# Experts in two groups, six batches beside the last batch's chain and two behind it

**Profiler page.** How to read it: one execution, slowest core, us unless ns; L and a number is a source line. 1 busy time by engine, 2 the same in 40 slices (tenths; PEclk the granted TensorE clock), 3 DMA queues, 4 the chain that set the end, 5 groups by cost and what they waited for, 6 DMA issues and landing times. The chain is left out here.

```text
span 347.7 us, 7344 instructions
## 1 busy us (share of the span) xinstructions
PE 310.0 (89%) x2573; PEld 267.0 (77%) x2573; DVE 210.9 (61%) x520; ACT 237.3 (68%) x880; POOL 115.3 (33%) x116
## 2 busy tenths in 40 slices
PE   0598999999999999999999999999998866469796
PEld 0466878898888889898989898888977755359795
DVE  1335558876786778577865986585478236311664
ACT  3319787886987879688968887887778542436121
POOL 4026553253533333342335242534243322020000
PEclk9999999999999999999999999999999896669999
DMA  5960000000000000000000000000006500000034
GB/s 158 367 211 2 1 2 3 1 2 0 2 3 2 2 2 1 2 2 1 3 2 0 3 0 2 2 2 2 0 3 137 108 0 3 0 1 2 0 104 139
DMA packets 10005, 11.07 MB, mean 32 GB/s; under 512 B 720, under 2 KB 9104, under 8 KB 9968
## 3 DMA queue, kind: packets, MB, share of 16 engines
q1 hardware_dynamic: 9201, 9.68, 9.7%
q10 hardware_dynamic: 560, 0.53, 0.6%
q0 software_dynamic: 208, 0.40, 0.3%
HBM read 8.51 MB, written 2.10 MB: 31 GB/s over the span
## 5 line engine op out<-in xcount | busy, mean ns | idle before, releaser
L259 POOL TENSOR_TENSOR prob<-prob,prob_rec 128x480 f32<-128x480 f32 x64 | 64.1, 1011 | 147.9 <-DVE prob_rec L633 147.9
L378 ACT ACTIVATE prob<-scores_ps,neg_max 128x120 f32<-128x120 f32 x256 | 88.3, 379 | 3.1 <-DVE neg_max L622 3.0
L378 ACT ACTIVATION_READ_ACCUMULATOR prob<-scores_ps,neg_max 128x1 f32 x256 | 57.8, 226 | 0.0
L622 DVE TENSOR_REDUCE neg_max<-scores_ps 128x8 f32<-128x960 f32 x32 | 36.9, 1153 | 25.8 <-PE scores_ps L902 25.6
L339 ACT ACTIVATE attn_h<-attn_ps 128x512 fp32r<-128x512 f32 x32 | 19.1, 597 | 32.9 <-PE attn_ps L924 32.9
L838 PE MATMUL y_ps<-wo_h,attn_h 128*128 128x256 f32 x128 | 37.1, 290 | 4.9 <-DVE attn_l L566 4.8
L339 ACT ACTIVATE probT<-probT_ps 120x512 f32<-120x512 f32 x64 | 38.3, 599 | 4.4 <-PE probT_ps L913 4.4
L913 PE MATMUL probT_ps<-ident,prob 128*120 128x128 f32 x256 | 40.5, 281 | 0.0
L838 PE MATMUL proj_ps<-xT_h,wq_h 128*128 128x256 f32 x128 | 39.4, 307 | 0.8 <-ACT k_t L339 0.8
L902 PEld LDWEIGHTS scores_ps<-k_t,q_t 64*128 64x128 f32 x512 | 31.9, 191 | 9.0 <-issue 8.0
L902 PE MATMUL scores_ps<-k_t,q_t 64*128 64x120 f32 x512 | 37.9, 289 | 1.0 <-ACT prob L378 1.0
(11 more groups left out here) (150 smaller groups left out, 697.3 us busy)
## 6 DMA issues: line engine op xcount, KB each, us to landing
out_dram<-out_t SPq DMA_DIRECT2D x8, 256.0 KB, 2.1
x_all<-in_x_dram SPq DMA_DIRECT2D x1, 1536.0 KB, 15.9
slot_in<-in_L_xattn_Wo_dram SPq DMA_DIRECT2D x1, 1024.0 KB, 17.9
w_t<-in_L_ffn_w_dram SPq DMA_DIRECT2D x1, 1024.0 KB
x_all<-in_x_dram SPq DMA_DIRECT2D x2, 256.0 KB, 8.0
slot_in<-in_L_xattn_Wq_dram ACTq DMA_DIRECT2D x1, 512.0 KB, 10.5
wk<-in_L_xattn_Wk_dram SPq DMA_DIRECT2D x1, 512.0 KB, 10.8
wv<-in_L_xattn_Wv_dram SPq DMA_DIRECT2D x1, 512.0 KB, 12.1
```

The source lines that it names most:

```text
L259: nc.gpsimd.tensor_tensor(pr, pr, prob_rec[:, i % 2, u, :, :].unsqueeze(3).broadcast_to([P, 2, NT, M]), ALU.mult).then_inc(prob_ready, 1)
L378: last = nc.scalar.activation(prob[:, i % 2, u, h, t, :], scores_ps[:, h, j:j + M], ACT.Exp, bias=neg_max[:, i % 2, h, u, t:t + 1], accum_ ...
L622: V.tensor_reduce(neg_max[:, i % 2, :, :, :].rearrange("p h u t -> p h (u t)"), scores_ps[:, :, 0:4 * M].rearrange("p h (j m) -> p h j m", ...
```

**Timings so far.**

| | value |
|---|---|
| median of 3 runs | 348.86 us |
| profiled execution, its own time | 349.5 us |
| its span | 347.7 us |
| mean granted TensorE clock | 0.966 |
| PE busy | 310.0 us (89%) |
| PEld (weight loads) busy | 267.0 us (77%) |
| ScalarE (ACT) busy | 237.3 us (68%) |
| VectorE (DVE) busy | 210.9 us (61%) |
| GpSimd (POOL) busy | 115.3 us (33%) |

**Reference program.**

```python
x = x + tanh(g_xattn) * xattn(layernorm(x), ctx)     # q, k, v, softmax, @ Wo + bo
xn = layernorm(x) * gamma + beta
logits = einsum('bnd,des->bnes', l2norm(xn) * scale, l2norm(mu, axis=0))
dispatch = softmax(logits, axis=1)                   # over the 256 tokens
combine = softmax(logits.reshape(B, N, E * S))       # over the 256 slots
slot_in = einsum('bnd,bnes->besd', xn, dispatch)
h = gelu(einsum('besd,edh->besh', slot_in, w1) + b1)
slot_out = einsum('besh,ehd->besd', h, w2) + b2
x = x + tanh(g_ffn) * einsum('besd,bnes->bnd', slot_out, combine)
```

**Change tried.** The experts are split in group A (batches 0 to 5) and group B (batches 6 and 7). `hidden(0)` and `hidden(1)` of group A are issued in the last turn of the loop, and their second layer, additions, transposes and combinations of batches 0 to 4 are placed between the steps of the last batch's chain; group B follows the last `slot_in_copy`. Two experts share the 128 partitions: experts 2j and 2j+1 write the upper and lower 64 rows of one hidden tile, and their second layer reads 64 rows each. The output bias is no longer a 65th row; VectorE adds it on the way from PSUM to `soA`/`soB`. The weights w1 and w2 have their own place and are loaded early; the row of ones on GpSimd is gone. Gelu stands in ScalarE's order twice, with logarithms and exponentials of the last batch between.

```diff
@@ storage and banks
+    GB = 2
+    GA = B - GB
+    EP = E // 2
-        hid_ps = (mix_ps[0], mix_ps[1], probT_ps, attn_ps)
-        so_ps = (proj_ps, y_ps, mix_ps[0], mix_ps[1])
-        back_ps = (probT_ps, attn_ps)
+        hid_ps = (mix_ps[0], mix_ps[1], attn_ps, y_ps)
+        so_ps = ((proj_ps, probT_ps), mix_ps)
+        back_ps = (attn_ps, y_ps)
...
-            w2_t = sb(experts, "w2_t", [H + 1, E, D])
-            hidT = sb(experts, "hidT", [H + 1, E, S, B])
-            soT = sb(experts, "soT", [P, DC, E, S, B])
+            hidA = sb(experts, "hidA", [P, EP, GA * S])
+            hidB = sb(experts, "hidB", [P, EP, GB * S])
+            soA = sb(experts, "soA", [P, DC, GA, E, S])
+            soB = sb(experts, "soB", [P, DC, GB, E, S])
@@ block.sync
-            sp.wait_ge(q_done, ND)
-            sp.wait_ge(k_done, ND // 2)
-            sp.wait_ge(v_done, ND // 2)
+            sp.wait_ge(mul_ready, 1)
             sp.dma_start(w1_t[:, :, :, :], w1.rearrange("e (c p) h -> p e c h", p=P)).then_inc(exp_loaded, 16)
-            sp.dma_start(w2_t[0:H, :, :], w2.rearrange("e h d -> h e d")).then_inc(exp_loaded, 16)
-            sp.dma_start(w2_t[H:H + 1, :, :], b2.rearrange("(o e) d -> o e d", o=1)).then_inc(exp_loaded, 16)
+            sp.dma_start(w2_t[:, :, :], w2.rearrange("(k two) h d -> (two h) k d", two=2)).then_inc(exp_loaded, 16)
@@ block.gpsimd
-            nc.gpsimd.memset(hidT[H:H + 1, :, :, :], 1.0).then_inc(ones_ready, 1)
@@ block.scalar, in the loop
                     exps(i + 1, 0)
+                if b == B - 1 and d == 2:
+                    slot_in_copy(b - 2)
+                if i < ND - 1:
                     exps(i + 1, 1)
+                if i == ND - 1:
+                    disp_exp(B - 2)
+                    comb_exp(B - 2)
@@ block.scalar, behind the loop
+            def gelus(k, hid):
                 act.wait_ge(hid_done, k + 1)
+                g = k % 2
+                n = hid.shape[2]
+                for j in range(EP // 2):
+                    last = nc.scalar.activation(hid[:, g * EP // 2 + j, :], hid_ps[k][:, j * n:(j + 1) * n], ACT.Gelu,
+                                                bias=biasT[:, g * EP // 2 + j:g * EP // 2 + j + 1])
                 last.then_inc(hid_ready, 1)
...
+            gelus(0, hidA)
+            gelus(1, hidA)
+            attn_high(ND - 1)
+            disp_high(B - 2)
+            guess2(B - 1)
+            slot_in_copy(B - 2)
+            combT_high(B - 2)
+            xn2T_high(B - 1)
+            square_sums(B - 1)
+            so_high(0)
+            guess3(B - 1)
+            so_high(1)
             logits_scaled(B - 1)
+            so_high(2)
             disp_exp(B - 1)
             comb_exp(B - 1)
+            so_high(3)
+            so_high(4)
             disp_high(B - 1)
+            so_high(5)
+            slot_in_copy(B - 1)
+            gelus(2, hidB)
+            gelus(3, hidB)
             combT_high(B - 1)
+            so_high(6)
+            so_high(7)
@@ block.vector
+            def so_bias(k, so):
+                c = k % DC
+                g = k // DC % 2
+                for h in range(2):
+                    dve.wait_ge(so_done, k + 1)
+                    e = slice(g * EP + h, (g + 1) * EP, 2)
+                    bias = biasT[:, EP + c * E + g * EP + h:EP + c * E + (g + 1) * EP:2]
+                    nb = so.shape[2]
+                    last = V.tensor_tensor(so[:, c, :, e, :].rearrange("p b e s -> p e b s"),
+                                           so_ps[k % 2][h][:, 0:EP // 2 * nb * S].rearrange("p (e b s) -> p e b s", b=nb, s=S),
+                                           bias.unsqueeze(2).unsqueeze(3).broadcast_to([P, EP // 2, nb, S]), ALU.add)
+                last.then_inc(so_ready, 1)
...
+            attn_low(ND - 1)
+            so_bias(0, soA)
+            so_bias(1, soA)
+            x1_add(B - 1)
+            x1_stats(B - 1)
+            disp_low(B - 2)
+            x1_gamma(B - 1)
+            x1_hat(B - 1)
+            so_bias(2, soA)
+            combT_low(B - 2)
+            so_bias(3, soA)
+            xn2T_low(B - 1)
+            guard_norm(B - 1)
+            xn2_high(B - 1)
+            so_low(0)
+            token_scale(B - 1)
+            so_low(1)
+            mix_out(0)
...
@@ block.tensor
+            def hidden(k, first, nb):
+                n = nb * S
+                for j in range(EP // 2):
+                    for h in range(2):
+                        e = k % 2 * EP + 2 * j + h
+                        for c in range(DC):
+                            last = nc.tensor.matmul(hid_ps[k][h * H:(h + 1) * H, j * n:(j + 1) * n], w1_t[:, e, c, :],
+                                                    slot_in[:, c, first:first + nb, e, :], start=c == 0, stop=c == DC - 1)
+                last.then_inc(hid_done, 1)
+
+            def outputs(k, hid):
+                c = k % DC
+                g = k // DC % 2
+                n = hid.shape[2]
+                pe.wait_ge(hid_ready, k // DC + 1)
+                wait(pe, so_ready, k - 1)
+                for j in range(EP // 2):
+                    for h in range(2):
+                        w = slice(h * H, (h + 1) * H)
+                        last = nc.tensor.matmul(so_ps[k % 2][h][:, j * n:(j + 1) * n],
+                                                w2_t[w, g * EP // 2 + j, c * P:(c + 1) * P],
+                                                hid[w, g * EP // 2 + j, :], start=True, stop=True)
+                last.then_inc(so_done, 1)
...
+                if i == ND - 2:
+                    pe.wait_ge(xn2Tl_ready, B - 1)
+                    slot_inputs(B - 3)
+                if i == ND - 1:
+                    pe.wait_ge(exp_loaded, 32)
+                    pe.wait_ge(slotin_ready, GA)
+                    pe.wait_ge(exp_done, 2 * ND)
+                    hidden(0, 0, GA)
+                    hidden(1, 0, GA)
...
+            attend(ND - 1)
+            pe.wait_ge(probT_ready, 2 * ND)
+            pe.wait_ge(v_ready, ND // 2)
+            outputs(0, hidA)
+            pe.wait_ge(hid_ready, 2)
+            outputs(1, hidA)
+            output_projection(ND - 1)
+            transpose_disp(B - 2)
+            outputs(2, hidA)
             slot_inputs(B - 2)
             transpose_comb(B - 2)
+            outputs(3, hidA)
             transpose_xn2(B - 1)
+            pe.wait_ge(attnl_ready, ND)
+            transpose_back(0)
             logits(B - 1)
+            pe.wait_ge(x1_ready, B)
+            transpose_back(1)
+            combine(0)
             transpose_logits(B - 1)
+            transpose_back(2)
+            combine(1)
+            transpose_back(3)
+            combine(2)
             transpose_disp(B - 1)
+            transpose_back(4)
+            combine(3)
+            slot_inputs(B - 1)
+            transpose_back(5)
+            combine(4)
             transpose_comb(B - 1)
+            pe.wait_ge(sol_ready, GA)
+            hidden(2, GA, GB)
+            hidden(3, GA, GB)
+            combine(5)
+            outputs(4, hidB)
+            pe.wait_ge(out_ready, GA)
+            outputs(5, hidB)
+            outputs(6, hidB)
+            outputs(7, hidB)
+            transpose_back(6)
+            transpose_back(7)
+            combine(6)
+            combine(7)
```

More of the change, by code:

```diff
@@ L44, in flamingo_layer @@
     ND = B * DUOS
+    GB = 2
+    GA = B - GB
+    EP = E // 2
+    assert 2 * H == P and 8 * E // 2 * GA <= 512
     with ExitStack() as top:
@@ L94, in flamingo_layer @@
         ident = sb(top, "ident", [P, P])
-        b1_in = sb(top, "b1_in", [E, H])
-        b1T = sb(top, "b1T", [H, E])
+        b1_in = sb(top, "b1_in", [EP, P])
+        b2_in = sb(top, "b2_in", [E, D])
+        biasT = sb(top, "biasT", [P, EP + DC * E])
+        w1_t = sb(top, "w1_t", [P, E, DC, H])
+        w2_t = sb(top, "w2_t", [P, EP, D])
         gates = sb(top, "gates", [P, 2])
@@ L137, in flamingo_layer @@
             mu_raw, mu_sq = comb, logit
-            mu_nt = sb(attention, "mu_nt", [P, 5, ES])
+            mu_nt = w2_t[:, 0:5, :]
             ones = sb(attention, "ones", [P, P])
         with ExitStack() as experts:
-            w1_t = sb(experts, "w1_t", [P, E, DC, H])
-            w2_t = sb(experts, "w2_t", [H + 1, E, D])
-            hidT = sb(experts, "hidT", [H + 1, E, S, B])
-            soT = sb(experts, "soT", [P, DC, E, S, B])
+            hidA = sb(experts, "hidA", [P, EP, GA * S])
+            hidB = sb(experts, "hidB", [P, EP, GB * S])
+            soA = sb(experts, "soA", [P, DC, GA, E, S])
+            soB = sb(experts, "soB", [P, DC, GB, E, S])
             so_h = sb(experts, "so_h", [P, MR, EC, D], F32R)
@@ L159, in flamingo_layer @@
         muguess_ready, murn_ready, muunit_ready = sem("muguess_ready"), sem("murn_ready"), sem("muunit_ready")
-        b1T_done, b1T_ready = sem("b1T_done"), sem("b1T_ready")
+        biasT_done, biasT_ready = sem("biasT_done"), sem("biasT_ready")
```

(98 more changed lines are left out.)

**Outcome.** Faster: a run takes 3.2% less time than it did.

The changed kernel takes 339.41 us (median of 4 runs, 337.65 to 342.88), the kernel before 349.03 us (median of 4 runs beside it). The ratio is 0.968, 95% interval 0.964 to 0.973. The profiled execution took 337.65 us, the shortest of the four; its span is 335.8 us and its mean granted TensorE clock 0.985.

A forecast was written before the change was run, and what follows sets the result against it. The prediction took PE as full in the steady part and the tail as bound by the latency of the last batch's chain. Its terms, -16 + 5 + 8 - 4 = -7 us, gave 341.5 us, range 334 to 348.5.

The forecast's parts named there:

- The end becomes 16 us shorter: Behind the last slot-input copy: with only two batches left, about 17 us remain of 33.1, so 16 us leave.
- Five microseconds more before the last output projection's result: In PE's order before the last output projection: six batches' first layer (5.4 us) with second-layer work adds 5 us.
- The chain of the last batch grows by 8 us of inserted work and gets 4 us back from the clock: Last batch's chain, 290 to 312 us: moved work delays it 8 us; denser matmuls keep the clock higher, returning about 4.
- Two further table loads: ScalarE in the last batch's chain: two more function table loads of 1.28 us, counted within the +8 us delay.
- The way to the other side: Last batch's chain: inserted evictions, combinations and table reloads grow it 20 us instead of 9, ending at 353 us; slower 0.10.

**Why the prediction was right, and which of its steps was off.**

The gain has two causes that work together. Expert work of six batches, which stood behind the last batch's chain of small steps (from its attention's residual to the copy of its slot inputs), now stands beside it, and the matmuls of two experts overlap, so that the moved work is short enough to fit there. In the profiled executions the stretch from the copy of the last slot inputs to the last output shrank from 33.1 to 17.0 us, and the path up to that copy grew by only 3.0 us, counted from the residual of the seventh batch, which stands ahead of the change. Each cause alone gave about a third of the gain: with the pairing and nothing moved the ratio to the kernel before was 0.990, with the move kept and most of the overlap taken away 0.988, with both 0.968. The granted clock alone, kept at 1.00 in the chain by unused transposes, gave 0.990 with an interval up to 1.000.

The prediction said 341.5 us with a range of 334 to 348.5, and 339.41 us came out. It added up a net of -7 us (-16 + 5 + 8 - 4). In the profiled executions the end gave -16.0, the way to the last output projection +1.2 and the chain +1.8, together -13.0 us. The medians are 9.6 us apart: 1.2 us of the difference were lost ahead of the change, and most of the rest is that the profiled execution of the changed kernel was the shortest of its four. So the number came out closer than the steps did, and part of that is luck.

**The end becomes 16 us shorter: it did, by 16.0 us.** This term was right only in its sum. The first layer of the last two batches was taken as 3.9 us and took 2.0, because the matmuls of two experts that share the partitions overlap. A gelu of 1.2 us was counted as exposed and ran beside the combination of batch 5. Against these, the last two combinations were taken as 3.1 us and took 5.5, because the granted clock had fallen to its lower level, half of full speed (0.53 on average from 327 to 333 us), and 0.75 us passed between the copy and the first layer. With PE kept busy in the 3 us ahead of the combinations, the same 24 matmuls took 2.9 us in the profiled execution at clock 1.00.

**Five microseconds more before the last output projection's result: it was 1.2 us.** This is the step that was furthest off. Between the residuals of the seventh and of the last batch the kernel before needed 30.4 us and the changed one 31.7. The residual itself came 2.4 us later (287.36 to 289.75), but 1.2 of these were there before the change could act. The forecast scaled the first layer with the batches, 7.2 x 6/8 = 5.4 us, as if the matmuls still ran one after the other. They took 2.84 us. With the matmuls of one half of the partitions all issued before those of the other half, the starts inside one half were 82 to 83 ns apart (5.3 us for 64), all 64 spread over 4.4 us instead of 2.7, and that stretch grew to 35.7 us, 5.2 over the kernel before, part of it at a clock of 0.50. The kernel then took 345.78 us.

So the overlap was worth 1.0% with nothing moved and 2.0% with the move. The two parts alone, 1.0% and 1.2%, add up to less than the 3.2% of both, but only by about the width of the intervals, so that they help each other is likely and not shown beyond doubt. That work without overlap fills the chain so far that it delays it is what the profile suggests (the chain took 29.4 us instead of 26.4), but the clock was also lower in that profile. At equal mean clock (0.984 and 0.985) the two kernels were still 5.5 us apart of the 6.4 between their medians, in one run each.

The Trainium skill, "TensorE: Matmul & The Clock Gate", Part 3 on row and column tiling, says that matmuls which use different parts of the array run at the same time, and the trace agrees: between the order that pushes the pairs apart and the one that alternates them, with equal durations of 246 ns, the spread of the 64 starts fell from 4.4 to 2.7 us.

**The chain of the last batch grows by 8 us of inserted work and gets 4 us back from the clock: it grew by 1.8 us net instead of 4.** The direction of both parts was right. The clock is worth 4.6 us: the kernel before, with idle PE time in the chain filled by unused transposes, ran the chain in 20.0 instead of 24.6 us at clock 1.00. Against these 20.0 us the changed kernel's 26.4 show 6.4 us of inserted delay. Of these, up to 2.9 us are table loads and about 3.5 the remaining work. This subtraction uses single profiled executions, and the clock of the changed kernel was 0.87, not 1.00, from 290 to 303 us, so the 3.5 us still hold some clock.

**Two further table loads: it was five.** Gelu in ScalarE's order ahead of the last logarithms and exponentials drops the table that held both, and each logarithm and each exponential then brought its own load of 1.28 us. With one load of the table that holds both functions, put into ScalarE's idle time, the chain took 23.4 instead of 26.4 us and the kernel 335.11 us, a ratio of 0.961 (interval 0.954 to 0.968, against 0.964 to 0.973 with the four loads), so the size of the gain over the whole kernel is not settled. The Trainium skill, "ScalarE: Activation LUTs", section "Table sets: the hidden batching unit", says that one set holds logarithm and exponential, so that a logarithm and then an exponential need one load, and that calls should be batched by set. The changed kernel had four loads for two such pairs; the trace agrees once that set is loaded by hand. Its section "What ACT_TABLE_LOAD costs" puts a switch at about 2.66 us, 1283 ns for the load and the rest for a drain. Here the load took 1.28 us, it began 0.02 us after the activation ahead of it (290.18 + 0.60) and the next one started 0.01 us behind it (290.80 to 292.09), and the measurement decides.

The way to the other side, a chain longer by 20 us, did not happen. The inserted additions, combinations and outputs fell mostly into idle time of VectorE and PE, and the chain's own steps waited about 3.5 us for them.

**What to carry to other kernels.**

When a long stage follows a latency-bound chain, split the stage by its data, so that only the last part depends on the chain, and price the moved work at the rate that its tiling allows: without the overlap of the matmuls of two experts most of the gain was gone here (0.988 instead of 0.968). Compare stages between profiles by durations from a mark ahead of the change, as executions of the same code reached such a mark up to 2 us apart. When functions of different tables are mixed in the order of ScalarE, count one load for each change and look in the timeline at whether pairs such as logarithm and exponential share one. Look at the granted clock where short bursts of PE work end a stage: it was 0.53 here just where PE was the path.

**What the runs showed of the hardware.**

- Float32 matmuls with 64 output partitions and 96 columns, alternating between the two halves, started 2.84 us / 64 = 44 ns apart, and inside one half 82 to 83 ns apart. Each is recorded as 246 ns long in both orders.
- In 3 us in which PE was busy for 1.45 us the mean clock was 0.79, and in the 6 us behind them, with the last two combinations, 0.53; these took nearly twice as long (5.50 us instead of 2.9). When transposes of the identity filled PE's idle time there, the clock stayed at 1.00 in the profiled execution. In the chain of the kernel before, 88 such transposes raised the clock from 0.64 and 0.55 to 1.00.
- Keeping the clock up in one place did not keep it up in the next: after the filled chain the first combination ran at half clock (2.93 us instead of 1.70).
